# Expert tiles of a two-layer graph network with routed experts: down weights read in place, the second bias on VectorE, both up weights staged by VectorE, and one register load for two tiles

## The chip, the cores and the metric

The kernel runs on one core of a Trainium2 chip. The metric is the device time of one execution in microseconds (us); shorter is better. The time of the kernel before is the median of three runs, 1728.83 us (1726.56 to 1733.02).

## What is computed

The input is 128 graphs of 128 nodes with 128 features each. Two layers follow each other, and each has an attention part and a part with experts. The part with experts is, cut to what matters:

```python
gate_logits = x_flat @ Wg + bg + bias
topk_vals, topk_idx = jax.lax.top_k(gate_logits, TOP_K)         # 2 of 8 experts for each node
h = jax.nn.relu(jnp.einsum('td,edh->teh', x_flat, W1) + b1)     # 128 -> 256, gelu in layer 1
y = jnp.einsum('teh,ehd->ted', h, W2) + b2                      # 256 -> 128
out = jnp.einsum('ted,te->td', y, combine)                      # weighted sum of the two experts
x = x + out
```

All of it is float32. W1 and b1 are called the up weights here, W2 the down weights, and b2 the second bias. The combine weights of a node are its two softmax shares.

## The kernel before

**Stages.** Each layer runs an attention stage over 32 blocks of four graphs, in which nodes are also routed: every node gets a pair of experts (28 pairs), and GpSimd scatters its row (128 features, mean, reciprocal deviation, two combine weights, its own number: 133 columns) into a region of that pair in DRAM (`rows_by_pair`). Then comes a tile stage over NT = 155 tiles of 128 rows, all rows of a tile having the same pair. The change is in the tile stage, which runs twice (310 tiles).

**The table.** At the end of the attention stage VectorE works out, for each tile, its first row and the numbers of its lower and upper expert; TensorE transposes them into one PSUM bank, and VectorE copies them to SBUF as `table`, three rows of 256 integers. SyncE, VectorE and ScalarE each read one number per tile from it into a register with `value_load`, which is three instructions: the load (TENSOR_LOAD), a register operation that compares the number with its bounds (FUSED_REGOPS) and an assertion (SEQ_ASSERT). A further register operation turns the number into an address.

**A tile.** The engines run a written-out software pipeline; what stands in an engine's list for step t is:
- SyncE loads the rows of tile t into `xs` (eight buffers), after the store of the tile that had the buffer before has landed (`y_out`).
- VectorE normalises them (`xsn`, L1149) and copies the lower expert's 578 columns (W1, b1, W2, packed b2) from `experts` to the staging buffer (`weights`, L1151). Then, for tile t-3, it forms `ya` (L1159: lower result times its combine weight plus the row) and `yo` (L1162: upper result times its weight plus `ya`), both read from PSUM.
- ScalarE copies the upper expert's 578 columns (L846), copies the transposed rows from PSUM (`xsT`, L849) and applies the activation to tile t-1 (`hh`, four instructions, L854).
- TensorE transposes `xsn` of tile t (L680), multiplies tile t-1 by the up weights (four float32 matmuls, L687), and for tile t-2 first adds the second bias by a bf16 matmul of three rows (L695; b2 is split into three bf16 parts that stand in the last 64 columns of a packed expert, by `pack_b2`) and then multiplies by the down weights (four float32 matmuls, L700). A float32 matmul shows in the trace as two weight loads and two matmuls.
- GpSimd scatters `yo` of finished tiles to the output rows (L475).

**Order.** Nothing is scheduled by a program: the order on each engine is that of the code, and semaphores (`xsn_done`, `staged`, `act_done`, `y_done`, `ya_done`, ...) join the engines. A register operation or a register load runs in the engine's sequencer, in the order of the list.

Of the kernel before, what the change touches and what calls it, by code (L numbers as in the profile page):

```python
# [27 lines left out]
BF16 = mybir.dt.bfloat16  # L28
# [17 lines left out]
PACK = LAST + P // 2  # L46
# [6 lines left out]
def build_program(nc, x, adj, gnn_w, gnn_a, gate_w, gate_b, w1, b1, w2, b2, consts, out):  # L53
# [11 lines left out]
    ROUTE_LINKS, PLACE_LINKS, PLAN_LINKS, PACK_LINKS = 24, 3, 21, 8  # L65
# [7 lines left out]
    with ExitStack() as ctx:  # L73
# [23 lines left out]
        experts = sb("experts", [P, NE, PACK])  # L97
# [74 lines left out]
        table = sb("table", [3, TB], I32)  # L172
# [8 lines left out]
        b2_rows = weights[0:3, 0:NE * P]  # L181
        b2_part = weights[0:3, NE * P:5 * NE * P // 2].bitcast(BF16).rearrange("p (k c) -> p k c", k=3)
# [11 lines left out]
        experts_in, b2_in, packed = sem("experts_in"), sem("b2_in"), sem("packed")  # L194
# [14 lines left out]
        staged_upper = sem("staged_upper")  # L209
# [83 lines left out]
        def _(sp):  # L293
# [24 lines left out]

            for l in range(2):
# [3 lines left out]
                if l == 0:  # L323
                    sp.wait_ge(consts_pool, 4)
                    sp.dma_start(rows_dram[NPAIR * CAP:NPAIR * CAP + P], no_row[:, :]).then_inc(padded, 16)
                else:
                    sp.wait_ge(staged, NT)
                    sp.wait_ge(staged_upper, NT)
# [7 lines left out]
                sp.dma_start(b2_rows[:, :], b2[l].rearrange("e d -> (e d)").partition_broadcast(3)).then_inc(b2_in, 16)  # L336
# [8 lines left out]
                def load_rows(t, j, b):  # L345
                    if there(t, 0, NT):
                        col = slice(t, t + 1) if isinstance(t, int) else bass.ds(t, 1)
                        row = sp.value_load(table[0:1, col], min_val=0, max_val=NPAIR * CAP)  # L348
# [10 lines left out]
        def _(pool):  # L359
# [3 lines left out]
            pool.memset(experts[:, :, LAST:PACK], 0.0).then_inc(consts_pool, 1)  # L363
            pool.memset(onesb[:, :], 1.0)
# [117 lines left out]
        def _(pe):  # L482
# [13 lines left out]

            for l in range(2):
# [174 lines left out]
                for c in range(2):  # L672
                    mm = pe.transpose(T_[0:3, c * P:(c + 1) * P], tvals[:, c, :], ident[:, :])
                mm.then_inc(tableT_done, 1)

                def tile(t, j, b):
# [14 lines left out]
                    if there(t, 2, NT):  # L691
# [16 lines left out]
        def _(act):  # L708
# [9 lines left out]
            for l in range(2):  # L718
# [118 lines left out]
                act.wait_ge(packed, (l + 1) * PACK_LINKS)  # L837
                act.wait_ge(table_done, l + 1)

                def tile(t, j, b):  # L840
                    T = NT * l + t
                    if there(t, 0, NT):

                        col = slice(t, t + 1) if isinstance(t, int) else bass.ds(t, 1)
                        expert = act.value_load(table[2:3, col], min_val=0, max_val=NE - 1)
                        act.activation(wst[j % 4][:, 1, :], experts[:, bass.ds(expert, 1), :].rearrange(  # L846
                            "p a c -> p (a c)"), ACT.Copy).then_inc(staged_upper, 1)
                        act.wait_ge(xsT_done, T + 1)
                        act.activation(xsT[j % 2][:, :], XT_[j % 2][:, 0:P], ACT.Copy).then_inc(xsT_copied, 1)  # L849
                    if there(t, 1, NT):  # L850
                        k = (j - 1) % 4
                        act.wait_ge(hh_done, T)
                        for c in range(4):
# [9 lines left out]
        def _(dve):  # L863
# [15 lines left out]

            dve.wait_ge(consts_in, 16 * N_CONSTS)  # L880
# [5 lines left out]
            for l in range(2):  # L886
# [204 lines left out]
                def pack_b2():  # L1091

# [117 lines left out]
```

## Time and profile before

| | us |
|---|---|
| median of three runs | 1728.83 |
| the profiled execution, its own time | 1734.63 |
| its span in the trace | 1732.8 |
| stores of the tile stage of layer 0 (L475), first to last start | 437.6 to 791.6 |
| stores of the tile stage of layer 1, first to last start | 1374.5 to 1727.9 |
| one tile in either stage | 2.30 |
| the span less 310 tiles of 2.30 | 1020 |

The profile gives busy time by engine and by line, the granted clock of TensorE, and for each stretch what ran. An engine named with a q (DVEq, ACTq, SPq) is its sequencer, which runs register and load instructions; these are not in the busy time. PEld is TensorE's weight load, which overlaps its matmuls. A start time that follows another by less than the first one's duration means that the two overlapped in the engine's pipeline, so the distance between starts, not the duration, is what an instruction takes up.

### The profile page before, as it was taken

The page shows a single profiled execution, that of the slowest core. Times are in us where ns is not written, and L with a number is a line of the kernel's source. Part 1 is how long each engine was busy: PE and PEld are TensorE (multiplying, and loading weights), DVE is VectorE, ACT ScalarE, POOL GpSimd, SP SyncE. Part 2 cuts the span into 40 slices and gives each one's busy share as a digit, 9 for nine tenths or more (in the row PEclk, how much of TensorE's full clock was granted, in tenths as well). Part 3 has the DMA queues.
Part 4 walks back from the last instruction along what each step waited for, and adds up shares of the span by engine and source line. Part 5 has one row for each costly group of instructions (what it writes and reads, how often), then busy time and mean ns, then how long its engine had stood idle before and what let it go on. Part 6 is the DMA issues. An engine that isn't in the chain of part 4 may idle for free. (4 is left out here: it accounts for less than half of the span.)

```text
span 1732.8 us, 37822 instructions
## 1 busy us (share of the span) xinstructions
PE 1444.4 (83%) x10678; PEld 1266.3 (73%) x10728; DVE 1188.2 (69%) x3675; ACT 1211.5 (70%) x3964; POOL 1032.9 (60%) x1226
## 2 busy tenths in 40 slices
PE   5887777631999999996899989899962499999998
PEld 4776666520888888985788778778751488988887
DVE  3787777762566666663788999999975266666665
ACT  3876666610788888883998888878840388888886
POOL 4648878776444444445465587787766444444444
PEclk9988888755999999996998888889965699999999
DMA  7100000032121222116200000000004112222221
GB/s 209 45 1 25 26 25 24 31 77 56 50 59 53 61 57 59 56 47 177 68 2 2 2 20 20 19 19 17 24 24 89 48 53 56 57 58 57 58 61 28
DMA packets 118316, 83.04 MB, mean 48 GB/s; under 512 B 23549, under 2 KB 109841, under 8 KB 118108
## 3 DMA queue, kind: packets, MB, share of 16 engines
q1 hardware_dynamic: 95964, 44.43, 10.3%
q0 software_dynamic: 18112, 34.27, 6.1%
q10 hardware_dynamic: 4032, 1.91, 0.7%
q8 instruction: 88, 1.44, 0.4%
q14 instruction: 120, 0.98, 0.2%
HBM read 42.43 MB, written 41.63 MB: 49 GB/s over the span
## 5 line engine op out<-in xcount | busy, mean ns | idle before, releaser
L854 ACT ACTIVATE hh<-bank,weights 128x128 f32<-128x128 f32 x1240 | 353.6, 368 | 134.9 <-PE bank L687 134.9
L700 PE MATMUL bank<-weights,hh 128*128 128x128 f32 x2480 | 360.7, 289 | 0.0
L687 PE MATMUL bank<-xsT,weights 128*128 128x128 f32 x2480 | 331.6, 278 | 0.0
L700 PEld LDWEIGHTS bank<-weights,hh 128*128 128x128 f32 x2480 | 301.5, 192 | 37.4 <-issue 0.4
L453 POOL DMA_INDIRECT rows_by_pair<-X,idx_rows x256 | 261.8, 1023 | 85.8 <-issue 84.9
L687 PEld LDWEIGHTS bank<-xsT,weights 128*128 128x128 f32 x2480 | 305.5, 194 | 0.0
L475 POOL DMA_INDIRECT out_dram<-yo,xs x155 | 167.8, 1082 | 200.6 <-DVE yo L1162 176.6
L475 POOL DMA_INDIRECT between_blocks<-yo,xs x155 | 170.4, 1099 | 186.2 <-DVE yo L1162 176.6
L846 ACT ACTIVATE weights<-experts 128x578 f32 x310 | 217.2, 701 | 53.2 <-issue 53.2
L757 ACT ACTIVATE ps<-es,negm 128x128 f32<-128x128 f32 x640 | 248.9, 404 | 0.1
L1149 DVE TENSOR_SCALAR xsn<-xs 128x128 f32<-128x128 f32 x310 | 113.1, 365 | 190.4 <-issue 158.4
L1159 DVE SCALAR_TENSOR_TENSOR ya<-bank,xs 128x128 f32<-128x128 f32 x310 | 108.8, 351 | 143.6 <-PE bank L700 142.0
L594 PE MATMUL bank<-hsb,pT 128*128 128x32 f32 (+1 forms) x1280 | 188.0, 296 | 0.3 <-ACT pT L767 0.3
L594 PEld LDWEIGHTS bank<-hsb,pT 128*128 128x128 f32 x1280 | 177.2, 214 | 0.6 <-issue 0.6
L680 PE MATMUL bank<-ident,xsn 128*128 128x128 f32 x310 | 85.9, 277 | 87.0 <-DVE xsn L1149 87.0
L1151 DVE COPY weights<-experts 128x578 f32 x310 | 142.9, 461 | 0.5
L749 ACT ACTIVATE rel<-bank 128x512 f32<-128x512 f32 x160 | 96.4, 603 | 59.8 <-DVE nmx L915 59.7
L849 ACT ACTIVATE xsT<-bank 128x128 f32<-128x128 f32 x310 | 90.5, 292 | 64.0 <-PE bank L680 64.0
L915 DVE TENSOR_REDUCE nmx<-bank 128x4 f32<-128x512 f32 x160 | 108.5, 678 | 36.7 <-PE bank L555 19.6
L575 PE MATMUL bank<-ident,ps 128*128 128x128 f32 x640 | 110.1, 299 | 26.7 <-ACT ps L757 19.3
L757 ACT ACTIVATION_READ_ACCUMULATOR ps<-es,negm 128x1 f32 x640 | 130.3, 204 | 0.0
L399 POOL TENSOR_TENSOR mv<-mv,neghalf 128x8 f32<-128x8 f32 (+1 forms) x75 | 117.5, 1566 | 6.3
(159 smaller groups left out, 2712.6 us busy)
## 6 DMA issues: line engine op xcount, KB each, us to landing
xs<-rows_by_pair SPq DMA_DIRECT2D x310, 66.5 KB
X<-in_x_dram SPq DMA_DIRECT2D x32, 256.0 KB, 4.1
X<-between_blocks SPq DMA_DIRECT2D x32, 256.0 KB, 4.0
experts<-in_L_ffn_W_dram SPq DMA_DIRECT2D x32, 128.0 KB, 2.4
rows_by_pair<-X,idx_rows POOLq DMA_INDIRECT x256, 2.4
between_blocks<-yo,xs POOLq DMA_INDIRECT x155
out_dram<-yo,xs POOLq DMA_INDIRECT x155
rows_by_pair<-no_row SPq DMA_DIRECT2D x29, 66.5 KB
```

Source lines behind the costliest of these rows:

```text
L399: pool.tensor_tensor(var, var, neghalf[:, 0:(hi - lo) * QG], ALU.pow).then_inc(rstd, 1)
L453: pool.indirect_dma_start(rows_dram, bass.IndirectOffsetOnAxis(ap=idx_rows[l][:, n:n + 1], axis=0), X[:, n, :], None).then_inc(scattered, 16)
L475: pool.indirect_dma_start(result, bass.IndirectOffsetOnAxis(ap=xs[j][:, ROW - 1:ROW].bitcast(U32), axis=0), yo[j % 4][:, :], None, bounds_ ...
L575: mm = pe.transpose(PT_[:, i * P:(i + 1) * P], ps[k][:, i * P:(i + 1) * P], ident[:, :])
L594: mm = pe.matmul(O_[ph % 2][:, c], p_i, hsb[ph][:, c], start=True, stop=True)
L687: mm = pe.matmul(HH_[k][:, c * P:(c + 1) * P], wst[k][:, c // 2, (c % 2) * P:(c % 2 + 1) * P], xsT[k % 2][:, :], start=True, stop=True)
L700: mm = pe.matmul(y, hh[k % 2][:, 2 * e + c, :], wst[k][:, e, SECOND + c * P:SECOND + (c + 1) * P], start=False, stop=(e == c == 1))
L757: ins = act.activation(ps[k][:, i * P:(i + 1) * P], es[k][:, i * P:(i + 1) * P], ACT.Exp, bias=negm[ph if l == 0 else u][:, i:i + 1], accu ...
L846: act.activation(wst[j % 4][:, 1, :], experts[:, bass.ds(expert, 1), :].rearrange("p a c -> p (a c)"), ACT.Copy).then_inc(staged_upper, 1)
L854: ins = act.activation(hh[k % 2][:, c, :], HH_[k][:, c * P:(c + 1) * P], func, bias=wst[k][:, c // 2, HID + c % 2:HID + c % 2 + 1])
L1149: dve.tensor_scalar(xsn[j % 4][:, :], xs[j][:, 0:P], xs[j][:, P:P + 1], xs[j][:, P + 1:P + 2], ALU.subtract, ALU.mult).then_inc(xsn_done, 1)
L1151: dve.tensor_copy(wst[j % 4][:, 0, :], experts[:, bass.ds(expert, 1), :].rearrange("p a c -> p (a c)")).then_inc(staged, 1)
```

## The change

- **Down weights in place.** TensorE reads W2 of the two experts straight from `experts` as the moving operand of the four matmuls, at an address from a register; the staging buffer `wst` holds only W1 and b1 (258 columns for each expert). TensorE now has register work: a load of four numbers for two tiles, one register operation that takes a tile's pair, and one before each of the four matmuls.
- **Second bias on VectorE.** The bias matmul L695 and `pack_b2` are gone. b2 is loaded into all 128 partitions (`b2_all`). VectorE forms `xb_lo` (row plus lower bias times its weight) and `xb` (that plus upper bias times its weight), and `ya` adds `xb` instead of the row.
- **Staging by VectorE.** VectorE copies 258 columns for the lower and 258 for the upper expert. ScalarE's copy L846 and its register load are gone.
- **One load for two tiles.** The table is now `row_table` and `pair_table`, each on one partition. VectorE and TensorE load four numbers (two pairs) at every second tile, SyncE four row numbers at every fourth; `load` and `snap` have no comparison and no assertion.

```diff
-        weights = sb("weights", [P, 4 * 2 * PACK])
-        wst = [weights[:, k * 2 * PACK:(k + 1) * 2 * PACK].rearrange("p (e c) -> p e c", e=2) for k in range(4)]
+        wst = [sb(f"wst{k}", [P, 2, SECOND]) for k in range(4)]
+        xb_lo = two("xb_lo", [P, P])
+        xb = [sb(f"xb{k}", [P, P]) for k in range(4)]
...
-                sp.dma_start(b2_rows[:, :], b2[l].rearrange("e d -> (e d)").partition_broadcast(3)).then_inc(b2_in, 16)
+                sp.dma_start(b2_all[:, :, :].rearrange("p e d -> p (e d)"),
+                             b2[l].rearrange("e d -> (e d)").partition_broadcast(P)).then_inc(b2_in, 16)
...
-                        row = sp.value_load(table[0:1, col], min_val=0, max_val=NPAIR * CAP)
+                        if t % 4 == 0:
+                            sp.load(row_regs, row_table[0:1, t:t + 4])
+                        row = sp.snap(row_regs[t % 4], min_val=0, max_val=NPAIR * CAP)
```

On TensorE, in the function of one step:

```diff
+                    if there(t, 2, NT):
+                        if t % 2 == 0:
+                            pe.load(pair_regs, pair_table[0:1, t - 2:t, :])
+                        pair = [pe.snap(pair_regs[t % 2 * 2 + e], min_val=0, max_val=NE - 1) for e in range(2)]
...
-                        pe.wait_ge(staged_upper, T)
...
-                        pe.matmul(Y_[k % 2][:, 0:2 * P], onesb[0:3, :], wst[k][0:3, :, LAST:PACK].bitcast(BF16),
-                                  start=True, stop=False)
...
-                                mm = pe.matmul(y, hh[k % 2][:, 2 * e + c, :],
-                                               wst[k][:, e, SECOND + c * P:SECOND + (c + 1) * P],
-                                               start=False, stop=(e == c == 1))
+                                w2_c = experts[:, bass.ds(pair[e], 1), SECOND + c * P:SECOND + (c + 1) * P]
+                                mm = pe.matmul(y, hh[k % 2][:, 2 * e + c, :], w2_c.rearrange("p a d -> p (a d)"),
+                                               start=(c == 0), stop=(c == 1))
```

On ScalarE and, below it, on VectorE:

```diff
-                        expert = act.value_load(table[2:3, col], min_val=0, max_val=NE - 1)
-                        act.activation(wst[j % 4][:, 1, :], experts[:, bass.ds(expert, 1), :].rearrange(
-                            "p a c -> p (a c)"), ACT.Copy).then_inc(staged_upper, 1)
...
+                        if t % 2 == 0:
+                            dve.load(pair_regs, pair_table[0:1, t:t + 2, :])
                         held(xs_in[j], (b + (in_slot(j, TQ) * l + 1)) * 16)
-                        expert = dve.value_load(table[1:2, col], min_val=0, max_val=NE - 1)
+                        pair = [dve.snap(pair_regs[t % 2 * 2 + e], min_val=0, max_val=NE - 1) for e in range(2)]
...
-                        dve.tensor_copy(wst[j % 4][:, 0, :], experts[:, bass.ds(expert, 1), :].rearrange(
-                            "p a c -> p (a c)")).then_inc(staged, 1)
+                        for e in range(2):
+                            copied = dve.tensor_copy(wst[j % 4][:, e, :], experts[:, bass.ds(pair[e], 1), 0:SECOND].rearrange(
+                                "p a c -> p (a c)"))
+                        copied.then_inc(staged, 1)
+                        dve.scalar_tensor_tensor(xb_lo[j % 2][:, :], b2_pair[0], xs[j][:, P + 2:P + 3], xs[j][:, 0:P],
+                                                 ALU.mult, ALU.add).then_inc(xb_lo_done, 1)
...
                         dve.scalar_tensor_tensor(ya[k % 2][:, :], Y_[k % 2][:, 0:P], row[:, P + 2:P + 3],
-                                                 row[:, 0:P], ALU.mult, ALU.add).then_inc(ya_done, 1)
+                                                 xb[k][:, :], ALU.mult, ALU.add).then_inc(ya_done, 1)
+                    if there(t, 0, NT):
+                        dve.wait_ge(xb_lo_done, T + 1)
+                        dve.scalar_tensor_tensor(xb[j % 4][:, :], b2_pair[1], xs[j][:, P + 3:P + 4],
+                                                 xb_lo[j % 2][:, :], ALU.mult, ALU.add).then_inc(xb_done, 1)
+                    if there(t, 3, NT):
                         dve.wait_ge(ya_done, T - 2)
```

**How it moves instructions.** In the rows below ISA is a register operation (or, before, also the assertion), and a wait in brackets belongs to the row that it stands on. First VectorE in the middle of a tile stage before the change, two tiles, from one register load to the row ahead of the third:

```order
L1148 TENSOR_LOAD table [waits xs_in0]
L1148 ISA x2
L1149 TENSOR_SCALAR xsn0<-xs0 128x128
L1151 ISA
L1151 COPY weights<-experts 128x578
L1159 SCALAR_TENSOR_TENSOR ya1<-bank7,xs5 128x128 [waits y_done,y_out1]
L1162 SCALAR_TENSOR_TENSOR yo1<-bank7,xs5,ya1 128x128 [waits ya_done]
L1148 TENSOR_LOAD table [waits xs_in1]
L1148 ISA x2
L1149 TENSOR_SCALAR xsn1<-xs1 128x128
L1151 ISA
L1151 COPY weights<-experts 128x578
```

And VectorE at the same place after it, from the end of the step of an odd tile over the next, even one (`xb3` and `yo0` belong to the step before the load; the step of the odd tile has the same rows without the load):

```order
L1161 ISA [waits xb_lo_done]
L1161 SCALAR_TENSOR_TENSOR xb3<-b2_all,xs7,xb_lo1 128x128
L1165 SCALAR_TENSOR_TENSOR yo0<-bank6,xs4,ya0 128x128 [waits ya_done]
L1138 TENSOR_LOAD pair_table
L1140 ISA [waits xs_in0]
L1142 TENSOR_SCALAR xsn0<-xs0 128x128
L1145 ISA
L1145 COPY wst0<-experts 128x258
L1145 ISA
L1145 COPY wst0<-experts 128x258
L1148 ISA
L1148 SCALAR_TENSOR_TENSOR xb_lo0<-b2_all,xs0 128x128
```

One copy of 578 columns has become two of 258, two operations on the bias have come in (L1148, L1161), the second of them between `ya` and `yo`, and the load stands at every second tile, ahead of its xsn, without the two register rows behind it (one register operation of another kind, L1140, is left).

TensorE in two steps before the change:

```order
L680 MATMUL bank0<-ident,xsn0 128x128 [waits xsn_done]
L687 MATMUL bank5<-xsT1,weights 128x128 [waits xsT_copied,staged_upper,staged]
L687 MATMUL bank5<-xsT1,weights 128x128 x3
L695 MATMUL bank6<-weights,onesb 128x256 [waits act_done,yo_done]
L700 MATMUL bank6<-weights,hh0 128x128 x4
L680 MATMUL bank1<-ident,xsn1 128x128 [waits xsn_done]
L687 MATMUL bank2<-xsT0,weights 128x128 [waits xsT_copied,staged_upper,staged]
L687 MATMUL bank2<-xsT0,weights 128x128 x3
L695 MATMUL bank7<-weights,onesb 128x256 [waits act_done,yo_done]
L700 MATMUL bank7<-weights,hh1 128x128 x4
```

And TensorE in one step and the start of the next after it:

```order
L688 TENSOR_LOAD pair_table
L689 ISA
L692 MATMUL bank0<-ident,xsn2 128x128 [waits xsn_done]
L698 MATMUL bank3<-xsT1,wst1 128x128 [waits xsT_copied,staged]
L698 MATMUL bank3<-xsT1,wst1 128x128 x3
L710 ISA [waits act_done,yo_done]
L710 MATMUL bank6<-experts,hh0 128x128
L710 ISA
L710 MATMUL bank6<-experts,hh0 128x128
L710 ISA
L710 MATMUL bank6<-experts,hh0 128x128
L710 ISA
```

The row L695 is gone. A load now stands ahead of the transpose of every second tile, and a register operation ahead of each matmul that reads `experts`; the wait for `act_done` and `yo_done`, which stood on the bias matmul, now stands on the first of these register operations.

## Rows read from the trace of the kernel before

**Rows 1.** The page: busy us, share, instructions; and the chain that ended last, by line.
```profile
PE 1444.4 (83%) x10678; PEld 1266.3 (73%) x10728; DVE 1188.2 (69%) x3675; ACT 1211.5 (70%) x3964; POOL 1032.9 (60%) x1226
...
PE bank L700 10%; PE bank L687 8%; PE bank L695 2%; PE bank L680 1%; POOL rows_by_pair L453 0%; DMA rows_by_pair<-X,idx_rows 0%; DMA xs<-rows_by_pair 0%; POOLq L73 0%; SPq L348 0%; POOL out_dram L475 0%; SPq L352 0%; DVE weights L1151 0%; D
```

**Rows 2.** Stretches of a tile stage and an attention stage, columns in the head.
```profile
core 0: us, PE busy (x) PEld busy (x) DVE busy (x) ACT busy (x) POOL busy (x), PEclk, DMA share, GB/s
443.00:790.00 347.00, 346.84 (x2712) 310.36 (x2711) 212.37 (x600) 282.95 (x901) 165.96 (x151) 1.00 0.20 54
100.00:350.00 250.00, 189.84 (x1138) 161.53 (x1137) 190.71 (x722) 157.79 (x437) 189.48 (x243) 0.80 0.07 23
```

**Rows 3.** Timeline, TensorE's weight loads over one tile: start us, us, what.
```profile
602.05 0.97 PEld L687 LDWEIGHTS bank<-xsT,weights 128*128 128x128 f32 x8
603.14 0.09 PEld L695 LDWEIGHTS bank<-weights,onesb 3*128 3x128 bf16 x1
603.35 0.97 PEld L700 LDWEIGHTS bank<-weights,hh 128*128 128x128 f32 x8
604.24 0.14 PEld L680 LDWEIGHTS bank<-ident,xsn 128*128 128x128 f32 x1
```

**Rows 4.** Timeline, VectorE over one tile.
```profile
602.33 0.35 DVE L1159 SCALAR_TENSOR_TENSOR ya<-bank,xs 128x128 f32<-128x128 f32 x1 [0.45 <-PE bank L700]
602.71 0.35 DVE L1162 SCALAR_TENSOR_TENSOR yo<-bank,xs,ya 128x128 f32<-128x128 f32 x1
603.47 0.35 DVE L1149 TENSOR_SCALAR xsn<-xs 128x128 f32<-128x128 f32 x1 [0.41 <-issue]
603.73 0.45 DVE L1151 COPY weights<-experts 128x578 f32 x1
604.63 0.35 DVE L1159 SCALAR_TENSOR_TENSOR ya<-bank,xs 128x128 f32<-128x128 f32 x1 [0.44 <-PE bank L700]
```

**Rows 5.** Timeline, VectorE in the attention stage: eight in a row, and neighbours.
```profile
850.58 1.65 DVE L901 BATCH_NORM_STATS2 st<-X 128x6 f32<-128x128 f32 x8
...
843.80 0.68 DVE L933 SCALAR_TENSOR_TENSOR es<-bank,rel 128x512 f32<-128x512 f32 x1
844.40 0.67 DVE L915 TENSOR_REDUCE nmx<-bank 128x4 f32<-128x512 f32 x1
```

**Rows 6.** A small VectorE operation by its line: ns min/median/max, first and last start.
```profile
L1051 DVE TENSOR_SCALAR idx_rows<-slotf x16: 174/174/259, 125.6 to 1318.9; 128x16 uint32<-128x16 f32 x16
```

**Rows 7.** Sequencer instructions by line: ns min/median/max, first and last start.
```profile
L1148 DVEq TENSOR_LOAD <-table x310: 298/306/549, 423.4 to 1718.9; - x155
L1148 DVEq FUSED_REGOPS  x310: 190/190/213, 424.0 to 1719.3; - x155
L1148 DVEq SEQ_ASSERT  x310: 23/23/35, 424.3 to 1719.5; - x155
L1151 DVEq FUSED_REGOPS  x310: 57/57/65, 424.4 to 1719.6; - x155
L845 ACTq TENSOR_LOAD <-table x310: 272/283/409, 393.2 to 1719.0; - x155
L846 ACTq FUSED_REGOPS  x310: 46/46/57, 393.7 to 1719.6; - x155
L348 SPq TENSOR_LOAD <-table x310: 262/268/390, 420.2 to 1711.9; - x155
```

**Rows 8.** Timeline, ScalarE and GpSimd over one tile.
```profile
603.25 1.14 ACT L854 ACTIVATE hh<-bank,weights 128x128 f32<-128x128 f32 x4 [0.42 <-PE bank L687]
604.26 0.70 ACT L846 ACTIVATE weights<-experts 128x578 f32 x1
...
601.62 1.12 POOL L475 DMA_INDIRECT between_blocks<-yo,xs  x1 [1.19 <-DVE yo L1162]
```

**Rows 9.** Timeline, VectorE: the first operation of pack_b2 and the first tile.
```profile
383.49 0.67 DVE L1096 CAST weights<-weights 3x1024 bf16<-3x1024 f32 x1
...
424.36 0.72 DVE L1149 TENSOR_SCALAR xsn<-xs 128x128 f32<-128x128 f32 x1 [32.89 <-issue]
```

More of the change, by code:

```diff
@@ L45 @@
 LAST = SECOND + HID
-PACK = LAST + P // 2
 EPS = 1e-5
@@ L96, in build_program @@
         gbias = [sb(f"gbias{l}", [P, NE]) for l in range(2)]
-        experts = sb("experts", [P, NE, PACK])
+        experts = sb("experts", [P, NE, LAST])
+        b2_all = sb("b2_all", [P, NE, P])
         def two(name, shape, dt=F32):
@@ L171, in build_program @@
         base_i = sb("base_i", [P, NPAIR], I32)
-        table = sb("table", [3, TB], I32)
+        row_table = sb("row_table", [1, TB], I32)
+        pair_table = sb("pair_table", [1, TB, 2], I32)
         xs = [sb(f"xs{k}", [P, ROW]) for k in range(TQ)]
@@ L193, in build_program @@
         setup_pe, setup_act = sem("setup_pe"), sem("setup_act")
-        experts_in, b2_in, packed = sem("experts_in"), sem("b2_in"), sem("packed")
+        experts_in, b2_in = sem("experts_in"), sem("b2_in")
+        xb_lo_done, xb_done = sem("xb_lo_done"), sem("xb_done")
         x_in = [sem(f"x_in{j}") for j in range(RQ)]
@@ L317, in load_x @@
                 sp.dma_start(xcols(t, 0, P), src.rearrange("g p d -> p g d")).then_inc(x_in[j], 16)
+            row_regs = [sp.alloc_register(f"row{k}") for k in range(4)]
             for l in range(2):
@@ L327, in _ @@
                     sp.wait_ge(staged, NT)
-                    sp.wait_ge(staged_upper, NT)
+                    sp.wait_ge(y_done, NT)
+                    sp.wait_ge(xb_done, NT)
                 for e in range(NE):
@@ L495, in _ @@
             pe.wait_ge(consts_dve, 3)
+            pair_regs = [pe.alloc_register(f"pair{k}") for k in range(4)]
             for l in range(2):
@@ L672, in _ @@
                 for c in range(2):
-                    mm = pe.transpose(T_[0:3, c * P:(c + 1) * P], tvals[:, c, :], ident[:, :])
+                    for k in range(3):
+                        at = bank[k][0:1, c * P:(c + 1) * P]
+                        mm = pe.transpose(at, tvals[:, c, k:k + 1], ident[:, :])
                 mm.then_inc(tableT_done, 1)
+                pe.wait_ge(experts_in, 16 * 3 * NE * (l + 1))
+                pe.wait_ge(table_done, l + 1)
                 def tile(t, j, b):
                     T = NT * l + t
+                    if there(t, 2, NT):
+                        if t % 2 == 0:
+                            pe.load(pair_regs, pair_table[0:1, t - 2:t, :])
+                        pair = [pe.snap(pair_regs[t % 2 * 2 + e], min_val=0, max_val=NE - 1) for e in range(2)]
                     if there(t, 0, NT):
@@ L852, in tile @@
                         act.wait_ge(hh_done, T)
+                        act.wait_ge(staged, T)
                         for c in range(4):
@@ L878, in held @@
                 dve.sem_inc(absorbed, 1)
+            pair_regs = [dve.alloc_register(f"pair_of{k}") for k in range(4)]
             dve.wait_ge(consts_in, 16 * N_CONSTS)
@@ L1135, in _ @@
                 V.wait_ge(tableT_done, l + 1)
-                V.tensor_copy(table[:, :], T_[0:3, 0:TB]).then_inc(table_done, 1)
-                pack_b2()
+                V.tensor_copy(row_table[:, :], bank[0][0:1, 0:TB])
+                V.tensor_copy(pair_table[:, :, 0], bank[1][0:1, 0:TB])
+                V.tensor_copy(pair_table[:, :, 1], bank[2][0:1, 0:TB]).then_inc(table_done, 1)
                 V.wait_ge(experts_in, 16 * 3 * NE * (l + 1))
+                V.wait_ge(b2_in, 16 * (l + 1))
                 V.wait_ge(table_done, l + 1)
```

28 lines of the change are left out of this document (4 added, 24 removed).

## The prediction

> **What bounds the kernel now.** I read the page first. TensorE has the most busy time and the chain that ended last is almost all TensorE, on the two lines of the expert matmuls and the bias matmul [rows 1]. That says where to look, but it is an average. So next the stretches: in a tile stage TensorE is busy for 346.84 of 347 us at a granted clock of 1.00, with VectorE at 61%, ScalarE at 82% and GpSimd at 48% [rows 2]. Nothing but TensorE's own list sets the pace there. The timeline of one tile then gives the pace and what it is made of. A step is 2.30 us (from one ya to the next, [rows 4]), and there are 310 steps. On TensorE the starts are 1.09 us for the eight loads of L687 until the bias matmul, 0.21 for the bias matmul, 0.89 for the eight of L700, and the remaining 0.11 for the transpose [rows 3]. The reader should see that the two blocks of eight are equal work, yet the one ahead of the bias matmul takes 0.20 longer: the change to the small bf16 matmul costs time on top of its own.
>
> **The change part by part.**
>
> *Bias matmul out.* TensorE keeps 17 slots: eight at 0.89, eight at 0.89, one at 0.11. That is 1.90 (1.89 by the sum, rounded up for the seams) against 2.30, a gain of 0.40 for each tile, or 310 x 0.40 = 124 us. The lower bound of this term is 0.21, the matmul alone, if the 0.20 stays.
>
> *ScalarE.* It loses 0.70 and its load from each step and keeps 1.14 for hh [rows 8] and the copy of xsT. It was not the bound and gets farther from it, so this gives nothing by itself.
>
> *VectorE.* This is where I expect the new bound. What counts is the distance between starts. xsn takes 0.26 (603.47 to 603.73, [rows 4]), and I take 0.26 for xb_lo and xb too, which also read a per-row factor. For an operation from PSUM, the one of 512 columns lasts 0.68 and the next starts after 0.60 [rows 5], so 0.08 overlaps, and ya and yo of 0.35 take 0.27 each. The copy of 578 columns lasts 0.455 (0.45 in [rows 4]) and an operation of 16 columns 0.174 [rows 6]; on the line between them 258 columns last 0.30, and less the overlap take 0.21. The bounds of a copy are 0.12 (all of it in proportion, less 0.08) and 0.37 (none of it): 0.09 less each makes VectorE's step 0.18 shorter, 0.16 more each makes it 0.32 longer, and the kernel slower than before. The 0.174 of the small operation speaks for a point near the line. A step without a load is then 0.26 + 2 x 0.21 + 0.26 + 0.27 + 0.26 + 0.27 = 1.74.
>
> In a step with a load the sequencer matters. yo waits for ya, 0.38 after ya's start, and the sequencer's load comes behind that wait. From yo to xsn it is now 0.76 [rows 4], in which the load is 0.306, the comparison 0.190 and the assertion 0.023 [rows 7]. The last two go and a register operation of about 0.05 comes in: 0.60. So xsn starts 0.98 after ya, plus D, what a load of four numbers costs beyond one of one. Behind it are 0.26 + 0.42 + 0.26 = 0.94. Step: 1.92 + D. Two steps are 3.66 + D, and one is 1.83 + D/2 on average.
>
> *D.* No row shows a load of more than one number, so I bound it. Below it is 0 (all four in one access). Above it is 3 x 0.306 = 0.92 (four loads). Between them: a register operation takes 46 ns on ScalarE and 57 on VectorE, a ratio of 1.24, while a load takes 283 and 306 [rows 7]. If c is the part that follows the sequencer's clock and w the wait for memory, c + w = 283 and 1.24c + w = 306 give w = 187; with SyncE's 268 in place of 283, w is 110. I take the middle, 0.15, and let the four accesses follow each other: D = 3 x 0.15 = 0.45. The step is then 1.83 + 0.23 = 2.06 us, above TensorE's 1.90: VectorE bounds the stage, and what was won on TensorE is partly given back.
>
> The Trainium skill, Runtime: NRT & Kernel Launch, section Instruction fetch mechanics, puts such a load at about 200 ns for each register, also in bulk. The trace has 268 to 306 ns for one, so the figure does not fit one number; but by it four would be 0.80, D = 0.49 and the time about 1659, and reading two tiles at once would save hardly anything over two loads.
>
> *TensorE's registers.* A hh is ready 2.34 after the first load of its L687 (602.05 to 603.25 + 1.14, [rows 3, 8]); with 17 slots its matmul is due after 0.89 x 3 + 0.11 = 2.78, and the transpose behind it after 3.67. In the 1.33 between, the sequencer has five register operations of about 0.05 [rows 7] and at every second tile a load of 0.28 + 0.45 = 0.73, about 1.0 in all. It fits, with 0.3 left: I cost it at nothing. If that cover is gone, every 0.1 of lateness costs 0.1 x 155 = 16 us, and the transpose, xsT and the next hh are late with it.
>
> *The rest.* SyncE drops a comparison and three of four loads, and GpSimd has 1.12 of work in a step [rows 8]; both hide. pack_b2 goes, but it ran from 383.49 on, and the first xsn started at 424.36 after 32.89 of idle time [rows 9]; the scatter sets that, so nothing is gained. The larger load of b2 (4 KB for each partition) is issued long before its use. The clock should stay: it was 1.00 with TensorE full and 0.80 in an attention stage with TensorE 76% busy [rows 2]; at 2.06 it would be 1.90/2.06 = 92% busy. If the lower level came in part, TensorE would be the bound again.
>
> *Sum.* 310 x (2.30 - 2.06) = 76 us, less a little at the ends (the last steps of a stage are not bound by VectorE), so about 75. The profiled execution took 1734.6 with a span of 1732.8, 0.3% above the median of 1728.8. I take the gain off the median: **1653 us**.
>
> **The rivals.**
>
> *TensorE stays the bound (1605 us).* If the four accesses are one (D up to 0.14), or if VectorE's operations overlap more, the step is 1.90. For the second speaks that eight statistics operations of 128 columns take 1.65 together, 0.21 each [rows 5]. With 0.20 for xsn, xb_lo and xb the two steps are 1.56 and 1.80 + D, on average 1.68 + 0.23 = 1.91. Against it stands the 0.26 that xsn really takes, though a register operation lies in that gap too. Gain 124, time 1605. The Trainium skill, VectorE: DVE Perf Modes, section on the TRN2 errata, counts 58 cycles plus the columns from SBUF and 120 plus the columns from PSUM, at 0.96 GHz: 0.19 for xb and for a copy, 0.13 for xsn, 0.26 for ya. By it VectorE would need 1.78 even with D = 0.45. The trace's 0.26 for xsn does not agree, its statistics operations do.
>
> *The 0.20 stays on TensorE (1664 us).* If the gap belongs to the start of L700's group and not to the bf16 matmul, TensorE's step is 2.09 and the gain 310 x 0.21 = 65. The L700 block follows a bf16 matmul and itself takes the plain 0.89, which speaks against it.
>
> *No change (about 1726 us).* With D = 0.92 VectorE's step is 2.29 and the gain 3 us. The small difference between engines at one number (283 and 306) speaks for a large wait in it, but not for four full loads.
>
> *Slower.* TensorE's register operations hold its queue, so that a weight load no longer runs ahead under the matmul before it. It decides from 0.40 / 4 = 0.10 lost at each of the four down matmuls. Full price: 0.20 of weight load (eight overlapped ones take 0.97 with starts 0.11 apart, [rows 3]) and 0.05 for the operation, at four places, 1.0 for each tile: step 2.90, and 310 x 0.60 = 186 us more, 1915. On VectorE a register operation (L1151) fits between xsn and a copy that start 0.26 apart, so it does not empty the engine there; no row shows one on TensorE.
>
> **How the numbers follow.** Forecast 0.45 (its own range 1614 to 1700, D from 0.2 to 0.75); TensorE the bound 0.30; the 0.20 stays 0.07; no change 0.08; slower 0.10. Low end 1600: below the full gain by 5 us for its rounding. High end 1700, D about 0.75; above it lie no change and slower, 0.18. About 0.5% (9 us) is what this measurement can tell from no change, so faster holds the first three, 0.82, same 0.08, slower 0.10.
>
> **What would show it.** L695 gone and the eight loads of both blocks 0.89 apart, or the second rival is right. TENSOR_LOAD of pair_table on DVEq at 0.75 us; near 0.31 it is the first rival, near 1.2 the third. Starts of xsn alternating, about 1.7 and 2.4 apart, with gaps on VectorE ahead of every second one marked issue, and short gaps on TensorE ahead of the transpose. If the gaps on TensorE lie ahead of the down matmuls, the slower rival is right. The attention stages should not move, and if they do my sum is wrong in a place I did not cost.

## The result, and the profile after

| | before | changed |
|---|---|---|
| median of the runs | 1729.94 us (4 runs, 1726.56 to 1733.02) | 1614.7 us (4 runs, 1612.47 to 1619.13) |
| ratio to before | | 0.9337, interval 0.9309 to 0.9366 |
| profiled execution, its span | 1734.63, 1732.8 us | 1613.41, 1611.5 us |

The kernel is 6.6% faster, 115 us by the medians. The profiled executions are 121.3 us apart in span, since that of before lies 4.7 us above its median.

First the page of the changed kernel: busy us, share and instructions of each engine, and the chain that ended last, by line. They answer to [rows 1].

```profile
PE 1327.4 (82%) x10426; PEld 1216.9 (76%) x10426; DVE 1295.5 (80%) x4593; ACT 1034.8 (64%) x3654; POOL 1013.8 (63%) x1225
...
PE bank L698 8%; PE bank L710 8%; PE bank L692 1%; POOL rows_by_pair L455 0%; POOL out_dram L477 0%; DMA xs<-rows_by_pair 0%; DMA out_dram<-yo,xs 0%; DMA rows_by_pair<-X,idx_rows 0%; POOLq L72 0%; DVE xb_lo L1148 0%; DVE wst L1145 0%; DVE xsn L1142 0%; DVE xb L1161 0%; SPq L350 0%; DVE yo L1165 0%
```

VectorE is at 80% of the span, a hair from TensorE, but the chain still goes over TensorE's two expert lines. Averages don't settle which of the two sets the pace, so next comes a stretch of a tile stage, which answers to [rows 2] (the columns are named in the head).

```profile
core 0: us, PE busy (x) PEld busy (x) DVE busy (x) ACT busy (x) POOL busy (x), PEclk, DMA share, GB/s
450.00:720.00 270.00, 269.86 (x2419) 269.54 (x2418) 255.27 (x996) 186.66 (x711) 148.48 (x142) 1.00 0.25 69
```

TensorE is busy for 269.86 of 270 us, at a granted clock of 1.00; VectorE has 5% to spare. The timeline of TensorE's weight loads over one tile says the same at close range and answers to [rows 3].

```profile
600.43 0.14 PEld L692 LDWEIGHTS bank<-ident,xsn 128*128 128x128 f32 x1
600.54 0.97 PEld L698 LDWEIGHTS bank<-xsT,wst 128*128 128x128 f32 x8
601.43 0.97 PEld L710 LDWEIGHTS bank<-experts,hh 128*128 128x128 f32 x8
602.33 0.14 PEld L692 LDWEIGHTS bank<-ident,xsn 128*128 128x128 f32 x1
```

Both blocks of eight are now 0.89 apart, the transpose is 0.11, and one tile follows the other after 1.90 us with no gap. The same time on VectorE, answering to [rows 4]. The load of four numbers stands ahead of the xsn of 601.78; those of 599.71 and 603.50 have none.

```profile
599.71 0.34 DVE L1142 TENSOR_SCALAR xsn<-xs 128x128 f32<-128x128 f32 x1
599.97 0.49 DVE L1145 COPY wst<-experts 128x258 f32 x2
600.37 0.35 DVE L1148 SCALAR_TENSOR_TENSOR xb_lo<-b_all,xs 128x128 f32<-128x128 f32 x1
600.80 0.35 DVE L1157 SCALAR_TENSOR_TENSOR ya<-bank,xs,xb 128x128 f32<-128x128 f32 x1
601.07 0.34 DVE L1161 SCALAR_TENSOR_TENSOR xb<-b_all,xs,xb_lo 128x128 f32<-128x128 f32 x1
601.33 0.35 DVE L1165 SCALAR_TENSOR_TENSOR yo<-bank,xs,ya 128x128 f32<-128x128 f32 x1
601.78 0.35 DVE L1142 TENSOR_SCALAR xsn<-xs 128x128 f32<-128x128 f32 x1
602.05 0.49 DVE L1145 COPY wst<-experts 128x258 f32 x2
602.45 0.34 DVE L1148 SCALAR_TENSOR_TENSOR xb_lo<-b_all,xs 128x128 f32<-128x128 f32 x1
602.72 0.34 DVE L1157 SCALAR_TENSOR_TENSOR ya<-bank,xs,xb 128x128 f32<-128x128 f32 x1
602.98 0.34 DVE L1161 SCALAR_TENSOR_TENSOR xb<-b_all,xs,xb_lo 128x128 f32<-128x128 f32 x1
603.24 0.34 DVE L1165 SCALAR_TENSOR_TENSOR yo<-bank,xs,ya 128x128 f32<-128x128 f32 x1
603.50 0.34 DVE L1142 TENSOR_SCALAR xsn<-xs 128x128 f32<-128x128 f32 x1
```

Two things are to be seen. From 601.78 to 603.50 is 1.72, a step in which VectorE waits for nothing, all of it back to back. In the step before it, yo to xsn is 0.45 instead of 0.26 (601.33 to 601.78), and xb_lo to ya is 0.43 instead of 0.27 (600.37 to 600.80). The first is the register load, in the second VectorE waits for TensorE. Without that last wait (0.43 - 0.27 = 0.16) the two steps are 1.72 and 1.91, so VectorE needs 1.81 on average, 0.09 less than TensorE's 1.90. That is all the room left. Last the sequencers, by line (ns min/median/max), answering to [rows 7]:

```profile
L1138 DVEq TENSOR_LOAD <-pair_table x156: 337/343/640, 387.7 to 1598.1; - x156
...
L688 PEldq TENSOR_LOAD <-pair_table x156: 327/332/520, 430.8 to 1602.4; - x156
...
L710 PEldq FUSED_REGOPS  x1240: 51/53/60, 437.4 to 1604.0; - x178
```

A load of four numbers takes 0.343, where one took 0.306. That row decides between the forecast and its first rival. Summed up: from the first yo to the last, the two tile stages are 61.5 and 60.5 us shorter, the way between them 4.6 shorter (over the experiments' profiles it varies by more than that, so I read nothing in it), and the first yo comes 5.3 us later than before. The last of these is a loss that no term of mine had.

### The profile page after: what moved, and what is told of

Its sections match the earlier page's. It is cut to its first block and busy times, and to the rows that moved or that the text cites. A ratio compares the mean times of both kernels' runs of the same rounds, so it can differ in the third digit from the quotient of the medians.

```text
span 1611.5 us, 38565 instructions
## 1 busy us (share of the span) xinstructions
PE 1327.4 (82%) x10426; PEld 1216.9 (76%) x10426; DVE 1295.5 (80%) x4593; ACT 1034.8 (64%) x3654; POOL 1013.8 (63%) x1225
## 3 DMA queue, kind: packets, MB, share of 16 engines
q10 hardware_dynamic: 4032, 1.91, 0.8%
## 5 line engine op out<-in xcount | busy, mean ns | idle before, releaser
L857 ACT ACTIVATE hh<-bank,wst 128x128 f32<-128x128 f32 x1240 | 354.8, 369 | 184.4 <-PE bank L698 183.8
L698 PE MATMUL bank<-xsT,wst 128*128 128x128 f32 x2480 | 331.5, 277 | 0.0
L710 PE MATMUL bank<-experts,hh 128*128 x2480 | 329.4, 276 | 1.1 <-ACT hh L857 1.1
L698 PEld LDWEIGHTS bank<-xsT,wst 128*128 128x128 f32 x2480 | 305.3, 194 | 0.0
L710 PEld LDWEIGHTS bank<-experts,hh 128*128 128x128 f32 x2480 | 303.5, 193 | 1.5 <-issue 1.5
L477 POOL DMA_INDIRECT out_dram<-yo,xs x155 | 161.2, 1040 | 145.9 <-issue 84.3
L477 POOL DMA_INDIRECT between_blocks<-yo,xs x155 | 162.1, 1046 | 137.1 <-DVE yo L1165 71.2
L1145 DVE COPY wst<-experts 128x258 f32 x620 | 155.5, 293 | 0.5
L1157 DVE SCALAR_TENSOR_TENSOR ya<-bank,xs,xb 128x128 f32<-128x128 f32 x310 | 107.5, 347 | 20.9 <-PE bank L710 6.1
L937 DVE SCALAR_TENSOR_TENSOR es<-bank,rel 128x512 f32<-128x512 f32 x160 | 107.6, 672 | 15.4 <-ACT rel L758 14.6
```

Of the source, the lines that this page charges most:

```text
L477: pool.indirect_dma_start(result, bass.IndirectOffsetOnAxis(ap=xs[j][:, ROW - 1:ROW].bitcast(U32), axis=0), yo[j % 4][:, :], None, bounds_ ...
L698: mm = pe.matmul(HH_[k][:, c * P:(c + 1) * P], wst[k][:, c // 2, (c % 2) * P:(c % 2 + 1) * P], xsT[k % 2][:, :], start=True, stop=True)
L710: mm = pe.matmul(y, hh[k % 2][:, 2 * e + c, :], w2_c.rearrange("p a d -> p (a d)"), start=(c == 0), stop=(c == 1))
L857: ins = act.activation(hh[k % 2][:, c, :], HH_[k][:, c * P:(c + 1) * P], func, bias=wst[k][:, c // 2, HID + c % 2:HID + c % 2 + 1])
L1145: copied = dve.tensor_copy(wst[j % 4][:, e, :], experts[:, bass.ds(pair[e], 1), 0:SECOND].rearrange("p a c -> p (a c)"))
```

## The experiments

The theory: TensorE's own list is still the bound; the whole gain is the bias matmul with the 0.20 beside it; all the other parts only make room for its removal, VectorE having 0.09 left. The rivals were that VectorE or a load sets part of the pace, that the other edits bring something by themselves, and, for the 0.20, that it comes from the change of number type or from the small number of rows. The shared runs of the kernel before were 1733.53, 1733.04 and 1732.16 us in the three groups; each ratio is to its own group.

**The bias matmul out of the old kernel, and nothing else.** The second bias is left out of this kernel's output.

```diff
-pe.matmul(Y_[k % 2][:, 0:2 * P], onesb[0:3, :], wst[k][0:3, :, LAST:PACK].bitcast(BF16),
-          start=True, stop=False)
 ...
-  start=False, stop=(e == c == 1))
+  start=(c == 0), stop=(c == 1))
```

> The kernel before without its bias matmul (the second bias is left out of the result); nothing else changed. Theory, the whole gain is the bias matmul's 0.40 on TensorE and the seams around it: the step falls from 2.30 to about 1.92 (TensorE's 17 slots are 1.90; VectorE's path from y to the next xsn was 1.58 of a step, plus 0.28 for the start of the last matmul and 0.06 for two semaphores, 1.92), time about 1612 us. Rival, ScalarE with its 0.70 copy is next in line: its step is hh 1.01, copy 0.58, xsT 0.2 by distances between starts plus waits, 2.0 to 2.1, time 1640 to 1670 us.

Measured: 1610.38 us, ratio 0.9292 (0.9265 to 0.9319). The step went to 1.90 at the median tile and 1.92 and 1.91 on average in the two stages. This takes the whole gain of the change and 4 us more by the medians (8 by the ratios). So the other parts together bring no time of their own; what they are for is to give the second bias a place, which this kernel leaves out. In the profiles its two stages are 5.2 us longer than those of the changed kernel, and its first yo comes 5.0 us sooner.

**The matmul put back into the changed kernel,** as one of zeros, three rows, 256 columns, bf16, ahead of the down matmuls. Then two of it, and then one with 128 rows in place of three.

```diff
+zerob = sb("zerob", [P, 2 * P], BF16)
 ...
+for i in range(1):
+    pe.matmul(Y_[k % 2][:, 0:2 * P], onesb[0:3, :], zerob[0:3, :],
+              start=(i == 0), stop=False)
 ...
-  start=(c == 0), stop=(c == 1))
+  start=False, stop=(e == c == 1))
```

One, with three rows:

> The changed kernel with a bf16 matmul of three rows and 256 columns put back ahead of the down matmuls; it adds zeros. Theory, the 0.20 seam belongs to the bf16 matmul: step 2.30, 310 x 0.40 = 124 us more, about 1739 us. Rival, the seam belongs to the start of the down group: only the matmul's 0.21 comes back, about 1680 us.

Two, with three rows each (`range(2)`):

> The same with two such bf16 matmuls of zeros in a row. Theory, the seam is paid once where bf16 follows float32 and back: the second adds 0.11 (its own load or its 256 columns), step 2.41, about 1773 us. Rival, every small matmul brings a seam of its own: the second adds 0.2 to 0.4, about 1800 to 1863 us.

One, with 128 rows (`onesb[0:128, :]`, `zerob[0:128, :]`):

> As the kernel with one bf16 matmul of zeros, but with 128 rows in place of three. Theory, the seam comes from the switch between float32 and bf16: the same time as with three rows, about 1739 us. Rival, it comes from the load of only three rows, which cannot run ahead under the matmuls before it: the seam goes, 0.11 to 0.21 remains, 1650 to 1680 us.

Measured: one 1738.55 (ratio 1.0021, 1.0005 to 1.0038), two 1773.05 (1.0234, 1.0208 to 1.0260), one of 128 rows 1648.63 (0.9516, 0.9491 to 0.9541). The first gives the whole gain back, which closes the argument from the other side. The third contradicts what I held: the type is the same, and most of the cost is gone. Here are TensorE's weight loads with three rows, then with 128.

```profile
600.39 0.97 PEld L700 LDWEIGHTS bank<-xsT,wst 128*128 128x128 f32 x8
601.48 0.09 PEld L709 LDWEIGHTS bank<-zerob,onesb 3*128 3x128 bf16 x1
601.69 0.97 PEld L715 LDWEIGHTS bank<-experts,hh 128*128 128x128 f32 x8
```

```profile
601.34 0.10 PEld L709 LDWEIGHTS bank<-zerob,onesb 128*128 128x128 bf16 x1
601.45 0.97 PEld L715 LDWEIGHTS bank<-experts,hh 128*128 128x128 f32 x8
```

The reader should look at the starts, not at the durations: the load itself is 0.09 and 0.10. With 128 rows it is one more slot of 0.11 and the step is 2.00. With three rows the block of eight ahead of it takes 1.09 and it takes 0.21, so it costs 0.41 in all, as in [rows 3]. The matmuls show it too: with three rows load and matmul start together (601.48 and 601.49), with 128 rows the load starts 0.11 ahead of its matmul (601.34 and 601.45). Here are the matmuls with three rows, then with 128.

```profile
601.49 0.28 PE L709 MATMUL bank<-zerob,onesb 3*128 3x256 bf16 x1
601.70 0.49 PE L715 MATMUL bank<-experts,hh 128*128 x2
```

```profile
601.45 0.27 PE L709 MATMUL bank<-zerob,onesb 128*128 128x256 bf16 x1
```

So the three-row load no longer runs ahead under the matmul before it, nor does the load behind it. Two in a row (step 2.41) pay for it only once and the second costs 0.11, as expected. Shown is that at the same type three rows bring the extra 0.30 and 128 rows do not. Why a load of few rows behaves so, no run here shows, and a float32 load of three rows was not tried.

**A load for each tile,** on VectorE and TensorE, two numbers each.

```diff
-if t % 2 == 0:
-    dve.load(pair_regs, pair_table[0:1, t:t + 2, :])
+at = t % 2 * 2
+dve.load(pair_regs[at:at + 2], pair_table[0:1, t:t + 1, :])
```

> The changed kernel with a load of two numbers for every tile on VectorE and TensorE, in place of four for every second. The load of four took 343 ns on VectorE where one number took 306, so a further number costs 12 ns and a load of two should take 318. Theory, every VectorE step then has the 0.19 stall of a load step, 1.72 + 0.19 = 1.91, level with TensorE's 1.90: 0 to 6 us more, 1615 to 1621 us. Rival, the stall is what decides: VectorE's late xsn moves TensorE each step, 2.0, about 1645 us.

Measured: 1681.22 us (ratio 0.9695, 0.9671 to 0.9718), 66 us over the changed kernel: beyond both expectations. The trace says why. First the two loads by line, then VectorE over one tile.

```profile
L1138 DVEq TENSOR_LOAD <-pair_table x310: 522/528/898, 383.6 to 1672.4; - x155
...
L688 PEldq TENSOR_LOAD <-pair_table x310: 532/537/724, 428.0 to 1676.9; - x155
```

```profile
600.48 0.35 DVE L1142 TENSOR_SCALAR xsn<-xs 128x128 f32<-128x128 f32 x1 [0.31 <-issue]
...
601.94 0.34 DVE L1165 SCALAR_TENSOR_TENSOR yo<-bank,xs,ya 128x128 f32<-128x128 f32 x1
602.58 0.35 DVE L1142 TENSOR_SCALAR xsn<-xs 128x128 f32<-128x128 f32 x1 [0.30 <-issue]
```

A load of two numbers takes 0.528, 0.22 more than one and 0.19 more than four. yo to xsn becomes 0.45 + 0.19 = 0.64 at every tile, and VectorE's step 1.46 + 0.64 = 2.10. Now VectorE is the bound, with no wait left between xb_lo and ya: 310 x (2.11 - 1.90) = 65 us, which is what was measured. Fetching two tiles at once is therefore no small saving: it is what keeps VectorE under TensorE. Of the 0.29 by which VectorE's mean step grew from 1.81, 0.10 comes from having a load at every tile and 0.19 from a load of two taking longer than one of four. By that sum (an estimate) a load of four at every tile would give 1.72 + 0.19 = 1.91, about TensorE's step; it was not run.

**Two loads with their checks on VectorE at each tile,** as the old kernel read its one number.

```diff
-if t % 2 == 0:
-    dve.load(pair_regs, pair_table[0:1, t:t + 2, :])
-pair = [dve.snap(pair_regs[t % 2 * 2 + e], min_val=0, max_val=NE - 1) for e in range(2)]
+pair = [dve.value_load(pair_table[0:1, t:t + 1, e:e + 1], min_val=0, max_val=NE - 1) for e in range(2)]
```

> The changed kernel with two single loads for every tile on VectorE, each with its comparison and assertion, as the kernel before read its number. Theory, VectorE becomes the bound: from yo to xsn 0.76 for the first, 0.55 for the second, less 0.15 by which the sequencer starts ahead of yo, in place of 0.26: step 1.72 - 0.26 + 1.16 = 2.62, about 1838 us, slower than before the change. Rival, the loads hide behind the queued operations: no change, 1615 us.

Measured: 1885.53 us (ratio 1.0875, 1.0840 to 1.0911), slower than the kernel before. Each number costs a load of 0.303, a register operation of 0.190 and an assertion of 0.023:

```profile
L1138 DVEq TENSOR_LOAD <-pair_table x620: 296/303/553, 422.9 to 1868.8; - x155
L1138 DVEq FUSED_REGOPS  x620: 190/190/212, 423.4 to 1869.2; - x155
L1138 DVEq SEQ_ASSERT  x620: 23/23/35, 423.7 to 1869.4; - x155
```

yo to xsn is 1.22 at most tiles, so the step is 1.46 + 1.22 = 2.68. The mean of the stage is 2.75, as one step in five is over 2.9. I had expected less; the direction holds. What makes those steps longer stays open.

**The down weights staged too,** so that TensorE needs no registers and VectorE copies 514 columns in place of 258.

```diff
-wst = [sb(f"wst{k}", [P, 2, SECOND]) for k in range(4)]
+wst = [sb(f"wst{k}", [P, 2, LAST]) for k in range(4)]
 ...
-w2_c = experts[:, bass.ds(pair[e], 1), SECOND + c * P:SECOND + (c + 1) * P]
+wst[k][:, e, SECOND + c * P:SECOND + (c + 1) * P]
```

> The changed kernel with the down weights staged by VectorE again (two copies of 514 columns) and no register work on TensorE. Theory, VectorE is 0.09 behind TensorE: each copy takes 0.13 more, its mean step goes from 1.81 to 2.08, 310 x 0.18 = 56 us more, about 1671 us. Rival, reading in place costs TensorE something that this gives back: nearer 1615 us.

Measured: 1669.34 us (ratio 0.9624, 0.9600 to 0.9648). VectorE now has no slack, and its steps with and without a load stand beside each other with no wait for TensorE in either:

```profile
599.68 0.35 DVE L1138 TENSOR_SCALAR xsn<-xs 128x128 f32<-128x128 f32 x1
599.94 0.77 DVE L1141 COPY wst<-experts 128x514 f32 x2
600.63 0.34 DVE L1144 SCALAR_TENSOR_TENSOR xb_lo<-b_all,xs 128x128 f32<-128x128 f32 x1
...
601.67 0.33 DVE L1138 TENSOR_SCALAR xsn<-xs 128x128 f32<-128x128 f32 x1
...
603.84 0.34 DVE L1138 TENSOR_SCALAR xsn<-xs 128x128 f32<-128x128 f32 x1
```

xsn to xsn alternates between 1.99 and 2.17, on average 2.08, and 310 x (2.08 - 1.90) = 56 us; measured 55 over the changed kernel. A copy of 514 columns takes 0.345 from start to start, one of 258 takes 0.205. Reading the down weights in place is thus the second part without which about half of the gain would have been lost.

**ScalarE copies the upper expert's 258 columns,** with a load of its own, so that VectorE gets 0.2 more room.

```diff
+act.activation(wst[j % 4][:, 1, :], experts[:, bass.ds(expert, 1), 0:SECOND].rearrange(
+    "p a c -> p (a c)"), ACT.Copy).then_inc(staged_upper, 1)
```

> The changed kernel with the upper expert's 258 columns copied by ScalarE again. Theory, TensorE is the bound and neither engine's relief matters: no change, within 3 us of 1615. Rival, ScalarE's load and copy push xsT of the next tile or hh late: 1620 to 1650 us.

Measured: 1614.5 us (ratio 0.9300, 0.9270 to 0.9329), no difference to the changed kernel. More room on VectorE brings nothing, since VectorE is not the bound. With the two experiments that take room away, this brackets it.

**The first tiles.** The first yo comes 17.4 us after the first xsn in the first layer and 8.3 in the second. GpSimd and VectorE in the changed kernel, at the start of the first tile stage:

```profile
422.33 6.42 POOL L466 TENSOR_SCALAR_AFFINE_SELECT pick_i<-pick_i 128x2048 bf16<-128x2048 bf16 x3
428.70 1.80 POOL L463 MEMSET pick_j<- 128x2048 bf16 x1
430.64 6.45 POOL L466 TENSOR_SCALAR_AFFINE_SELECT pick_j<-pick_j 128x2048 bf16<-128x2048 bf16 x3
```

```profile
424.57 2.30 DVE L1145 COPY wst<-experts 128x258 f32 x2
426.80 2.09 DVE L1148 SCALAR_TENSOR_TENSOR xb_lo<-b_all,xs 128x128 f32<-128x128 f32 x1
429.05 0.35 DVE L1161 SCALAR_TENSOR_TENSOR xb<-b_all,xs,xb_lo 128x128 f32<-128x128 f32 x1 [0.15 <-DVE xb_lo L1148]
429.32 1.26 DVE L1142 TENSOR_SCALAR xsn<-xs 128x128 f32<-128x128 f32 x1
...
433.07 2.01 DVE L1161 SCALAR_TENSOR_TENSOR xb<-b_all,xs,xb_lo 128x128 f32<-128x128 f32 x1
435.00 2.17 DVE L1142 TENSOR_SCALAR xsn<-xs 128x128 f32<-128x128 f32 x1
```

Most of VectorE's operations last up to 2.1 there in place of 0.3, and each of these ends 0.08 to 0.22 after one of GpSimd's instructions of 2 us does. The Trainium skill, SBUF — State Buffer, section "SBUF: two separate sides", says that VectorE and GpSimd share a pair of ports, that an operation of VectorE in its two-port mode takes it, that one with two inputs in SBUF takes it too, but only against an instruction of GpSimd that reads SBUF, and that whichever of the two engines comes second waits for the other's whole instruction. These ends agree with it, and so does the xb of 429.05: it has two inputs in SBUF and took its plain 0.35 while the MEMSET of 428.70, which reads nothing, was running. The xsn of 429.32 ended 0.08 after that MEMSET. The kernel before met the same instructions (its first yo came 12.0 us after its first xsn), with fewer operations of VectorE for each tile; the change puts three more on that path, one copy and the two on the bias. So I moved `pick_i` to the kernel's start, where GpSimd is idle, and `pick_j` to the second step of the first attention stage. In another kernel 30 bf16 matmuls, whose results nobody reads, keep TensorE at work while the last scatters run; and a third has both.

```diff
+build_pick(pick_i, 0)
 ...
+if l == 0 and t == 1:
+    build_pick(pick_j, HEADS[1])
```

```diff
+pe.wait_ge(near_end, l + 1)
+for i in range(30):
+    pe.matmul(bank[5][:, :], identb[:, :], maskneg[:, :].unsqueeze(1).to_broadcast([P, 4, P]),
+              start=True, stop=True)
```

The changed kernel once more, for these comparisons:

> The changed kernel once more, to compare the next three with on one chip: about 1615 us.

The pick tables early:

> The changed kernel with the two pick tables of GpSimd (eight operations of about 2 us) built while GpSimd waits for x at the start, in place of at the start of the first tile stage. Theory, VectorE's 2.1 us operations there (0.34 elsewhere) are held up by GpSimd's: from the first xsn to the first yo it takes 17.5 us in layer 0 and 8.4 in layer 1, so 9 us come off, less up to 2 for a later GpSimd at the start: 1606 to 1608 us. Rival, the slow start is hidden behind the rows' loads or TensorE's low clock: no change.

The matmuls ahead of the stage:

> The changed kernel with 30 bf16 matmuls of 512 columns into an unused bank on TensorE, from shortly before the last row scatter until the first tile is in, twice. Theory, the granted clock is then at its high level when the tiles begin: about 3 us off in layer 1 and less in layer 0, where VectorE is late: 1610 to 1613 us. Rival, the matmuls end after the first tile is in and cost what they win: 1615 us or more.

Both:

> Both of these. Theory, the two add up, and in layer 0 the clock counts too once VectorE is not held: 9 + 3 + 3, about 1600 us. Rival, one covers the other: 1606 us.

Measured, five runs each: changed again 1619.09 (ratio 0.9342, 0.9318 to 0.9365), tables early 1612.79 (0.9304, 0.9279 to 0.9328), matmuls 1612.92 (0.9304, 0.9283 to 0.9325), both 1607.94 (0.9285, 0.9263 to 0.9308). Only "both" lies clear of the changed kernel, and just so; the two single ones are not told apart from it. Both forecasts that counted on the early tables, 1606 to 1608 alone and about 1600 together, missed; together it is near the rival's 1606. The forecast for the matmuls alone, 1610 to 1613, held. In the trace the tables do what they should. VectorE at the same place in "tables early":

```profile
424.87 0.66 DVE L1148 COPY wst<-experts 128x258 f32 x2
425.44 0.34 DVE L1151 SCALAR_TENSOR_TENSOR xb_lo<-b_all,xs 128x128 f32<-128x128 f32 x1
425.94 0.35 DVE L1164 SCALAR_TENSOR_TENSOR xb<-b_all,xs,xb_lo 128x128 f32<-128x128 f32 x1 [0.15 <-DVE xb_lo L1151]
```

The first yo comes 7.2 us after the first xsn, 10 sooner. The granted clock of the first 20 us of the stage, 0.53 in the changed kernel, was 0.83 with the early tables, 0.68 with the matmuls and 1.00 with both, where the first yo came after 6.5:

```profile
423.00:443.00 20.00, 8.40 (x43) 7.84 (x44) 16.23 (x26) 3.91 (x14) 13.46 (x8) 0.53 0.12 28
```

```profile
423.00:443.00 20.00, 18.14 (x159) 17.76 (x160) 18.26 (x72) 12.51 (x48) 7.36 (x7) 1.00 0.19 54
```

(the changed kernel, then both; columns as above). The gain at the start does not come through in full: from the last yo of the first layer to the first xsn of the second it was 570.1 us in both profiles of the changed kernel, but 578.1, 575.6 and 574.3 in these three, 574.0 in the one where ScalarE copies and 582.0 in the one with a load for each tile. The kernel before had 575.0, and the old kernel without its bias matmul 570.9. The mean granted clock of that stretch was 0.83 where it took 570 and 0.81 in the two longest, with 0.82 to 0.83 in the others. These are single executions, and what makes the stretch differ by up to 12 us stays open.

## Why the prediction was right in its range and wrong in its bound

The time of 1614.7 lies in the range, 38 us below the forecast. The likeliest case did not come; the first rival did (TensorE stays the bound, step 1.90), at 10 us above its 1605. That the time is in the range is owed to this rival, whose full gain set the low end, and not to the mechanism that was forecast. In the profiles 2 us of the 10 are the stages and 5.3 the later start, against which stands the shorter way between the stages; the rest lies in how far the profiled executions are from the medians.

- *What bounds the kernel now* and *Bias matmul out*: right. Predicted 0.40 for each tile and 1.90; the step went from 2.30 to 1.90, and one experiment alone takes it out of the old kernel. That the 0.20 ahead of the bias matmul belongs to that matmul, and so goes with it, was right too. What I had not seen is that it hangs on its three rows.
- *VectorE*, the step without a load: predicted 1.74, measured 1.72. The copy of 258 columns, worked out as 0.21, takes 0.205.
- *D*: this is the term that failed. Predicted 0.45, with four accesses one after another at 0.15; measured 0.343 - 0.306 = 0.04. The load of two numbers shows that the idea of a price for each access was not absurd (0.22 for the second), but four are fetched for less than two. My two engines' clocks could never have shown that: they gave a wait inside one access, not how many accesses there are. With D = 0.04 the working of the prediction gives 1.83 + 0.02 = 1.85, below 1.90, and so the rival's answer, as its own sign (a load near 0.31) said.
- *The Trainium skill's figure*, Runtime: NRT & Kernel Launch, section Instruction fetch mechanics: about 200 ns for each register, also in bulk, said there of loads that the runtime puts in. Measured 306, 528 and 343 ns for one, two and four. The step from one to two fits it, that to four does not; the measurement decides. What the prediction drew from it, that a pair of tiles would save hardly anything over two loads, is wrong: it saves 66 us.
- *The step with a load*: predicted 1.92 + D, of which 0.98 + D from ya to xsn. With the measured D that is 1.96; measured 1.91 without the wait for TensorE, and 0.98 from ya to xsn (600.80 to 601.78). So this part was right to 0.05. Its 0.60 counts from the end of yo's wait, 0.38 behind the start of ya, and not from yo itself: xb now stands between ya and yo, so yo starts 0.53 behind ya, and the load starts 0.13 before yo, where it started 0.11 after it before (medians of the trace). With steps of 1.72 and 1.91 in place of 1.74 and 1.96, VectorE needs 1.81 in place of 1.85.
- *TensorE's registers*, at nothing: right. TensorE stood idle for 1.1 us in the whole kernel ahead of the matmuls of L710. The load there takes 0.33, less than the 0.73 assumed, and the register operations 0.053.
- *The rest*, at nothing: pack_b2 right (the first xsn at 424.31, before 424.36). ScalarE right: a copy given back to it changed nothing. The clock stayed at 1.00 in the stage.
- *Sum*: 310 x 0.40 = 124 against 122 in the two stages. What I did not cost is the start: the first yo comes 5.3 us later. The sum took it as given that VectorE's new work is on no path before the stage is in its rhythm, and at the start VectorE's operations last up to six times as long.
- *The slower rival*, TensorE's queue held by register operations, had 0.10; nothing of it showed. *No change*, D = 0.92, did not come either; but with two numbers at each tile D was 0.22 twice as often, and with checked loads the kernel did get slower than before. The change stands closer to those cases than its time shows.

## What to carry to other kernels

When one engine is relieved, compute the next one's step from starts, not durations, and price each register load by measurement: 0.19 us more for the load, with the load at every tile, made here the difference between a gain of 115 us and one of about 50. A small matmul of few rows between float32 blocks can cost more than its own time, here 0.41 us instead of 0.11. In the changed kernel with such a matmul of zeros, 128 rows in place of three took back 90 of the 124 us; whether the old kernel with its real bias would gain as much from it was not run. Look at the first microseconds of a stage separately: other engines may still be in the previous one.

## What the runs showed of the hardware that I had not expected

- A register load of one, two and four numbers took 0.306, 0.528 and 0.343 us on VectorE, 0.537 and 0.332 for two and four on TensorE. It isn't the place in memory: the pairs of even and of odd tiles, 8 bytes apart, both had a median of 528 ns. Why two should cost more than four, no run tells.
- A bf16 matmul of three rows with its weight load, between float32 matmuls of 128 rows, costs 0.41 us of TensorE's time, one of 128 rows 0.11. The Trainium skill, TensorE: Matmul & The Clock Gate, section Step-by-step: what each phase is for, says of a weight load that its time scales with the columns and that the number of rows doesn't matter. The durations agree (0.09 and 0.10); the 0.30 lies in the distances between the starts, so the load's own time does not price it.
- Operations of VectorE on 128 float32 columns last 2.0 to 2.2 us in place of 0.34 while GpSimd runs AFFINE_SELECT over tables of 2048 columns. With the tables built earlier, the same operations at that place took 0.34.
